# Context products of even and odd tiles in two halves of the accumulator, sums of the keys on VectorE

**Trace summary.** How to read it: one execution, slowest core, us unless ns; L and a number is a source line. 1 busy time by engine, 2 the same in 40 slices (tenths; PEclk the granted TensorE clock), 3 DMA queues, 4 the chain that set the end, 5 groups by cost and what they waited for, 6 DMA issues and landing times. The chain is left out here.

```text
span 1822.5 us, 18890 instructions
## 1 busy us (share of the span) xinstructions
PE 1596.5 (88%) x6298; PEld 972.4 (53%) x6299; DVE 945.9 (52%) x1881; ACT 662.5 (36%) x1251; POOL 359.8 (20%) x308
## 2 busy tenths in 40 slices
PE   6979999599899998599998699996888899976798
PEld 4545565456565554366664466663444366644464
DVE  7754563999983223211121467654777554556132
ACT  3455553754332111012121243314888534222121
POOL 0577777000000000244442000000000000000454
PEclk9989999899999998699999799998999899988899
DMA  6110000200303332844442911012010100065564
GB/s 179 35 35 2 2 2 2 72 1 1 85 1 104 103 104 52 267 123 124 127 131 63 274 52 34 17 55 56 28 35 8 66 1 28 1 202 177 146 174 125
DMA packets 91316, 140.98 MB, mean 77 GB/s; under 512 B 49480, under 2 KB 61756, under 8 KB 90988
## 3 DMA queue, kind: packets, MB, share of 16 engines
q1 hardware_dynamic: 53190, 92.31, 17.3%
q0 software_dynamic: 34912, 47.66, 10.1%
q10 hardware_dynamic: 3136, 0.01, 0.2%
HBM read 109.35 MB, written 34.10 MB: 79 GB/s over the span
## 5 line engine op out<-in xcount | busy, mean ns | idle before, releaser
L1584 POOL DMA_INDIRECT moe_ring<-normal_rows,LT x40 | 48.6, 1215 | 1150.2 <-DVE LT L1527 1103.1
L274 POOL DMA_INDIRECT edge_list<-KEY,EPOS x160 | 193.8, 1211 | 119.9 <-DVE EPOS L1437 59.2
L1646 PE MATMUL PS<-moe_W,moe_ring 128*125 x480 | 166.4, 497 | 3.0 <-ACT moe_ring L1708 3.0
L1668 PE MATMUL PS<-moe_W,moe_ring 128*125 x480 | 161.6, 486 | 2.1 <-ACT moe_ring L1718 2.1
L343 PE MATMUL PS<-dst_hot,src_hot 125*125 125x500 bf16 (+1 forms) x630 | 124.0, 355 | 21.0 <-DVE dst_hot L471 21.0
L828 PE MATMUL PS<-XN_layer,gcn_block 125*125 125x384 f32 x400 | 135.1, 494 | 0.0
L2282 PE MATMUL PS<-attention_P,hx 125*65 125x500 f32 (+1 forms) x240 | 99.0, 557 | 34.7 <-DVE attention_P L2173 34.6
L1766 DVE TENSOR_TENSOR moe_ring<-PS,moe_ring 125x768 f32<-125x768 f32 x40 | 38.3, 957 | 160.3 <-PE PS L1668 160.3
L1646 PEld LDWEIGHTS PS<-moe_W,moe_ring 128*125 128x125 f32 x480 | 89.0, 192 | 60.7 <-issue 8.5
L1668 PEld LDWEIGHTS PS<-moe_W,moe_ring 128*125 128x125 f32 x480 | 87.0, 188 | 57.1 <-issue 2.6
L343 PEld LDWEIGHTS PS<-dst_hot,src_hot 125*125 125x125 bf16 x630 | 84.0, 142 | 61.7 <-DVE dst_hot L471 24.5
(11 more groups left out here) (350 smaller groups left out, 2789.3 us busy)
## 6 DMA issues: line engine op xcount, KB each, us to landing
moe_W<-in_L_ffn_w_fc SPq DMA_DIRECT2D x8, 1152.0 KB, 7.9
moe_W<-in_L_ffn_w_proj SPq DMA_DIRECT2D x8, 1152.0 KB, 14.1
moe_W<-in_L_ffn_W SPq DMA_DIRECT2D x8, 1152.0 KB, 11.7
normal_rows<-moe_rt_Z SPq DMA_DIRECT2D x20, 336.0 KB
front_YG<-y_rows SPq DMA_DIRECT2D x10, 672.0 KB
attention_arms<-arms_rows SPq DMA_DIRECT2D x10, 546.9 KB
mixer_W<-in_L_mix_w_qkv SPq DMA_DIRECT2D x2, 2304.0 KB, 8.6
X<-in_x SPq DMA_DIRECT2D x5, 672.0 KB
```

Source lines behind the costliest of these rows:

```text
L274: pool.indirect_dma_start(out=k.edge_list, out_offset=bass.IndirectOffsetOnAxis(ap=k.EPOS[:, c:c + 1], axis=0), in_=k.KEY[:, c:c + 1], in_ ...
L1646: mm = pe.matmul(k.PS[0:PT, 2 + j % 2, 0:F0], XT[:, c, :], W1[:, bass.ds(e, 1), c, :].rearrange("p o n -> p (o n)"), start=(c == 0), stop= ...
L1668: mm = pe.matmul(k.PS[0:PT, 5 + h, 0:HALF], GT[:, c, :], W2[:, bass.ds(e, 1), c, h * HALF:(h + 1) * HALF].rearrange("p o n -> p (o n)"), s ...
```

**Old kernel.**

| | us |
|---|---|
| median of three runs | 1826.43 |
| the profiled execution, its own time | 1824.7 |
| its span | 1822.5 |
| TensorE matmul busy in the span | 1596.5 (88%) |
| VectorE busy in the span | 945.9 (52%) |
| TensorE busy, 216 to 232 us (16 us of `favor`) | 14.80 |
| VectorE busy, 216 to 232 us | 8.54 |
| GpSimd busy, 216 to 232 us | 11.08 |

**Task.**

```python
def _L0_mix_ref(x, proj, ln1_g, ln1_b, ...):
    h = _layernorm(x, ln1_g, ln1_b)
    qkv = h.reshape(B, N, H, Dh).transpose(0, 2, 1, 3)
    q_p = _softmax_features(qkv, proj, is_query=True)
    k_p = _softmax_features(qkv, proj, is_query=False)
    k_sum = jnp.sum(k_p, axis=-2)
    d_inv = 1.0 / jnp.einsum('bhnm,bhm->bhn', q_p, k_sum)
    ctx = jnp.einsum('bhnm,bhnd->bhmd', k_p, qkv)
    attn = jnp.einsum('bhnm,bhmd,bhn->bhnd', q_p, ctx, d_inv)
    x = x + attn.transpose(0, 2, 1, 3).reshape(B, N, E)
    ...
```

**Modification.** A head's ten context products are split: even tiles accumulate into partitions 0 to 63 of the bank, odd tiles into 64 to 127. The column of ones in `HV` goes. The turn of the context becomes a product with two stacked identities (`twin`), which also adds the two halves. The sums of the keys are made by VectorE over the ten tiles (`KS`), and by two one-column products over the partitions. In VectorE's order `top` moves ahead of the new sum, and `finish` of the head before stands behind it. The projection loses its zero blocks.

```diff
-                dve.memset(k.proj[:], 0.0).then_inc(copied, 1)
...
-                dve.wait_ge(copied, 1)
-                for j in range(2):
-                    half = slice(DH0 * j, DH0 * (j + 1))
-                    dve.tensor_copy(k.proj[half, j, :], k.PS[half, 7, 0:M0]).then_inc(copied, 1)
+                dve.tensor_copy(k.proj[:], k.PS[:, 7, 0:M0])
...
-        CTX = k.PS[0:DH0 + 1, 6, 0:M0]
+        CTX = k.PS[:, 6, 0:M0]
...
                 def context(h):
                     for t in range(NT):
-                        if t in (0, 4, 7):
-                            pe.wait_ge(s["kp"], G5 * h + {0: 3, 4: 4, 7: 5}[t])
-                        mm = pe.matmul(CTX, k.HV[:, t, h, :], KP[:, t, :], start=(t == 0), stop=(t == NT - 1))
+                        if t in (0, 4, 6):
+                            pe.wait_ge(s["kp"], G5 * h + {0: 3, 4: 4, 6: 5}[t])
+                        half = slice(DH0 * (t % 2), DH0 * (t % 2 + 1))
+                        mm = pe.matmul(CTX[half, :], k.HV[:, t, h, :], KP[:, t, :], start=(t < 2), stop=(t >= NT - 2))
                     mm.then_inc(s["ctx"], 1)
 
                 def turn_context(h):
                     pe.wait_ge(s["ct"], h + 1)
+                    pe.wait_ge(s["ks"], h + 1)
+                    pe.wait_ge(s["twin"], 2)
                     for m in range(2):
-                        mm = pe.transpose(CTXT[:, m, :], CT1[:, m * 128:(m + 1) * 128], k.ident[0:DH0 + 1, 0:DH0 + 1])
+                        pe.matmul(CTXT[:, m, 0:DH0], CT1[:, m * 128:(m + 1) * 128], twin[:], start=True, stop=True)
+                    for m in range(2):
+                        mm = pe.matmul(CTXT[:, m, DH0:DH0 + 1], KS[:, m * 128:(m + 1) * 128], k.ones[0:PT, 0:1],
+                                       start=True, stop=True)
                     mm.then_inc(s["ctT"], 1)
...
+                def key_sums(h):
+
+                    dve.wait_ge(s["kp"], G5 * (h + 1))
+                    if h >= 1:
+                        dve.wait_ge(s["ctT"], h)
+                    dve.tensor_reduce(KS[:], KP[:].rearrange("p t m -> p m t"), AX.X, ALU.add).then_inc(s["ks"], 1)
+
...
+                        if p < PAIRS - 1 and i == 1:
+                            top(p + 1)
+                        key_sums(h)
                         if h >= 1:
                             finish(h - 1)
-                        if p < PAIRS - 1 and i == 1:
-                            top(p + 1)
                 finish(HEADS0 - 1)
```

More of the change, by code:

```diff
@@ L605, in opening @@
     kept = k.features_kept = [k.lasting_sem(f"features_kept{i}") for i in range(2)]
-    folds, affine, gained, rows, plain, squared, summed, ones = (
-        k.sem(f"heads_{s}") for s in ("folds", "affine", "gained", "rows", "plain", "squared", "summed", "ones"))
-    loaded, proj_turned, copied = (k.sem(f"proj_{s}") for s in ("loaded", "turned", "copied"))
+    folds, affine, gained, rows, plain, squared, summed = (
+        k.sem(f"heads_{s}") for s in ("folds", "affine", "gained", "rows", "plain", "squared", "summed"))
+    loaded, proj_turned = (k.sem(f"proj_{s}") for s in ("loaded", "turned"))
     k.edges_placed = k.lasting_sem("edges_placed")
@@ L637, in _ @@
             def _(pool):
-                pool.memset(k.HV[:, :, :, DH0:DH0 + 1], 1.0).then_inc(ones, 1)
                 pool.wait_ge(edges.cleared, BOTH)
@@ L891, in favor @@
     names = ("u", "max", "bias", "peak", "peakT", "top", "spread", "shift", "decay", "q", "kp", "turned", "qt", "ctx", "ct",
-             "ctT", "cx", "ot", "otT", "num", "rden", "tmp", "added", "eps")
+             "ctT", "cx", "ot", "otT", "num", "rden", "tmp", "added", "eps", "ks", "twin")
     s = {n: k.sem(f"fav_{n}") for n in names}
@@ L898, in favor @@
         QE, KP, QT = sb("fav_QE", [PT, 4, NT, M0]), sb("fav_KP", [PT, NT, M0]), sb("fav_QT", [128, 2, 2, N])
-        CT1, OT, CX, eps = sb("fav_CT", [DH0 + 1, M0]), sb("fav_OT", [DH0 + 1, N]), sb("fav_CX", [128, 2, DH0 + 1]), sb("fav_eps", [128, 1])
+        KS = sb("fav_KS", [PT, M0])
+        CT1, OT, CX, eps = sb("fav_CT", [128, M0]), sb("fav_OT", [DH0 + 1, N]), sb("fav_CX", [128, 2, DH0 + 1]), sb("fav_eps", [128, 1])
         RM, NB, SK = sb("fav_RM", [PT, 4, NT]), sb("fav_NB", [PT, 4, NT]), sb("fav_SK", [PT, NT])
         pk, g1, NK = sb("fav_pk", [PT, 2]), sb("fav_g1", [1, 2]), sb("fav_NK", [PT, 2])
+        twin = sb("fav_twin", [128, DH0])
         RD, TM = sb("fav_RD", [PT, NT]), sb("fav_TM", [PT, NT, DH0])
@@ L935, in score @@
                             mm = pe.matmul(U(score_bank(p, g, i))[:, t % 2, :], k.FT[half, p, t * PT:(t + 1) * PT],
-                                           k.proj[half, i, :], start=True, stop=True)
+                                           k.proj[half, :], start=True, stop=True)
                     mm.then_inc(s["u"], 1)
@@ L1124, in _ @@
                 dve.memset(eps[:], EPS0).then_inc(s["eps"], 1)
+                for i in range(2):
+                    half = slice(DH0 * i, DH0 * (i + 1))
+                    dve.tensor_copy(twin[half, :], k.ident[half, half]).then_inc(s["twin"], 1)
                 for g in range(G5):
@@ L2642, in program @@
                 with ExitStack() as c2:
-                    k.HV = c2.enter_context(nc.sbuf_tensor("HV", [PT, NT, HEADS0, DH0 + 1], F32))
-                    k.proj = c2.enter_context(nc.sbuf_tensor("proj", [128, 2, M0], F32))
+                    k.HV = c2.enter_context(nc.sbuf_tensor("HV", [PT, NT, HEADS0, DH0], F32))
+                    k.proj = c2.enter_context(nc.sbuf_tensor("proj", [128, M0], F32))
                     k.DG = c2.enter_context(nc.sbuf_tensor("DG", [PT, NT, HEADS0], F32))
```

**Estimate beforehand.** GpSimd's scatters and the edge words' load behind them were taken to bound the stage, so of 6 to 18 us gained in the heads only 0.6 us could come forward: 1825.8 us, range 1821 to 1830.

**Outcome.** Slower: a run takes 2.1% more time than it did.

The kernel now takes 1865.09 us (median of four runs, 1863.46 to 1869.29) against 1826.66 us of the kernel before in the same comparison: a ratio of 1.0214, 95% interval 1.02 to 1.0228. It is 38 us slower.

A forecast was written before the change was run, and what follows sets the result against it.

The forecast's parts named there:

- Two halves make the context cheaper: TensorE's context products in the heads: 4.53 us a head falls to 2.8 us, 1.7 us less a head, 20 us in all.
- The sum takes at most 3.4 us a head: VectorE's added sum of 2560 elements a head, costed from a 512-element reduction of 0.68 us; at most 41 us in all.
- Part of the sum delays the turned context: In the heads, part of VectorE's added sum, at most 3.4 us a head, holds up the turned context.
- 0.5 to 1.5 us a head remain as a gain: Net saving expected in the twelve heads after the sum's delay; 6 to 18 us over the stage.
- VectorE is busy about half of the time: VectorE's load between about 110 and 322 us, where the sum adds at most 41 us.
- TensorE's gain cannot reach the end: At the stage's end, VectorE waits for the edge words' load behind GpSimd's unshortened queue; TensorE finishes earlier, then idles.
- The 0.6 us that were to come forward: At the next stage's start, the time VectorE outlasts the issue of the edge words' load; only this can come forward.
- this floor: GpSimd's last scatter ends at 317.5 us, edge words' load issues at 318.96, VectorE starts the next stage at 324.22.
- The strongest way to slower: In the heads, halves do not overlap and 1.7 us of each sum stands in the path: 20 us later, about 1845 us.

**Why the prediction was wrong.**

The forecast was no change, 1825.8 us within 1821 to 1830; 1865.09 us was measured. The main cause is VectorE's sum of the keys. It reads ten elements that lie 1 KB apart for each output, takes 4.58 us a head, and stands between the keys and the turn of the context, where TensorE waits for it: 25.3 us in ten waits. With the same 2560 elements read in the order in which they lie (which adds up other values) it took 2.82 us and the kernel 1827.81 us; with a sum of the first tile alone, nine tiles left out (0.41 us), the kernel took 1822.86 us, everything else left as it is.

Point by point:

- Two halves make the context cheaper, down to 2.8 us a head: right. It came to 2.6 us (31.2 us over twelve heads, 54.0 before). The Trainium skill, TensorEngine Tiling (Array Packing), section Theoretical Speedup, states up to a factor of 2 where the small dimension is at most 64; the trace agrees with 1.73.
- The sum takes at most 3.4 us a head, from a 512-element reduction of 0.68 us: the step that failed first, a term that was too small. That reduction read neighbouring elements, and the new one does not. Read in order, the 2560 elements did take less than the bound, 2.82 us; with 1 KB between them they took 4.58, so the bound was none. The Trainium skill, SBUF — State Buffer, in its section Door 1: The DMA port swizzle, says that the memory has lines of 16 bytes and that each access which goes on to a new line pays for it. The trace agrees in the direction: 1.79 ns an element at 1 KB steps (4.58/2560) and 1.10 in order.
- Part of the sum delays the turned context, but 0.5 to 1.5 us a head remain as a gain: wrong, and not by the stride alone. In the stage as changed each head costs 3.2 us more (38.8/12). Even with the sum in order the heads ended 4.3 us later than before the change. So the 1827.81 us of that run lie in the forecast range because the loss was small, not because a gain was hidden. Three terms were not in the sum at all. The new turn has 96 passes in place of 24: 18.6 us in place of 3.8, and still 14.1 us (7.4 + 6.7) with the sum of one tile, where the granted clock was 1.00: 10.3 us more than before, nearly half of the 22.8 us that the halves save. The shorter context waits for VectorE's keys: 7.2 us in place of 2.3. And TensorE loses clock when it waits idle: with six products that nobody reads ahead of each wait for the sum, the granted clock was 1.00 from 135 to 200 us and 0.97 from 200 to 264, in place of 0.89 and 0.88, and the kernel took 1851.97 us, 13 to 14 us less.
- VectorE is busy about half of the time, so most of the sum finds room: the average hid the place. VectorE idles while it waits for scores or for the turned output, but the sum is needed right after the last key, and the context that ran beside it had just been made shorter. With the ten context products put back one after another into one half and the sum kept, the kernel took 1859.44 us, no slower than with the halves.
- TensorE's gain cannot reach the end, as the edge words' load does not come forward: right, and shown by the sum of one tile. With it the heads ended 11.9 us earlier than before the change, VectorE then waited 12.16 us for the words, and the time was 1822.86 us, 0.9981 of before (0.9966 to 0.9995). The 0.6 us that were to come forward are not seen: the next stage started 1.3 us earlier, about as much as GpSimd's last scatter (1.2 us). But this floor holds on one side only. The heads had no more than 1.5 us in hand over it (324.22 - 322.70), so all of a loss in the heads beyond that shows.
- The strongest way to slower, halves that do not overlap and 1.7 us of each sum in the path, 1845 us: the halves do overlap. Of the sum more than that stood in the path (25.3 us of waits, 2.1 us a head), and the clock came on top.

The price of the sum could have been read nearer by. In the opening of the kernel before, VectorE makes a sum of 1600 elements to 160 outputs, the ten elements of each 640 bytes apart, and one of 1440 elements to 160 outputs from nine neighbours each:

```profile
L1435 DVE TENSOR_REDUCE edge_bin_place<-edge_bin_scan x1: 2949/2949/2949, 58.7 to 58.7; 125x160 f32<-125x1600 f32 x1
L259 DVE TENSOR_REDUCE edges_tile<-edge_bin_scan x1: 1653/1653/1653, 14.9 to 14.9; 125x160 f32<-125x1440 f32 x1
```

That is 1.84 ns an element with the step (2949/1600) and 1.15 without (1653/1440). At 1.84 ns the 2560 elements come to an estimate of 4.7 us, close to the 4.58 measured.

By TensorE's own accounts: 22.8 us less context; 14.8 us more turn; 10.4 us more attending, 4.7 us more scores and 3.4 us more turned queries at the lower clock; and waits of 45.4 us in place of 16.0, of which 25.3 are for the sum and 4.9 more for the keys. That is 39.9 us more, against 38.8 us by which the stage ends later.

**What to carry to other kernels.**

When work moves to an engine with idle time, ask when its result is wanted, not how idle the engine is: a saving on one engine that runs beside a new, longer step on another becomes waiting. Cost a reduction by its innermost step as well as by its number of elements, from a row with a like step. Where another queue sets the end of a stage with 1.5 us to spare, a gain ahead of it is worth almost nothing, and a loss of more than that is paid in full.

**What the runs showed of the hardware that was not expected.**

VectorE's float32 sum of 2560 elements to 256 outputs took 4.58 us where the ten elements of an output lie 1 KB apart and 2.82 us where they are neighbours.

With ten waits ahead of the turn in twelve heads, the longest 3.0 us, the granted clock between 200 and 264 us was 0.88, where it was 1.00 before the change. With products into an unused place in these waits, the longest wait left was 1.5 us and the clock 0.97, and the kernel with more work was 13 to 14 us faster. The Trainium skill, TensorE: Matmul & The Clock Gate, section What's actually happening, puts it so that the throttled clock is the default and activity releases it; these runs agree.
